# Reordering the last period of each cross-attention tile, and splitting the last output product and the first rotation across a stage boundary

## What was changed

In the last period of every tile the second score product comes ahead of the transposes of the next latents, the second value product ahead of the latents' value product, and that product waits for the copy of the turned latents alone (xt_ready) instead of the two copies behind it as well. VectorE takes the row maxima before it scales the output of the batch before. In the last tile the key/value columns of the first self-attention product come first and its query columns are split in three around the last value products and transposes; VectorE makes the rotation's terms and GpSimd their sum still in phase A. Half of the last output product (6 of 12 products) runs in phase A, half in layer 0 ahead of the first turn, and its sum is added to x there. Buffers that live across the boundary share memory with the rotation's and the mask stage's buffers.

```diff
+PROJECT_BEGUN = NKT * G // 2
...
         def _(pe):
             def v_latents(t):
                 out = next_bank(t - 1, 28)
-                pe.wait_ge(m_evac, m_xt(t) + 1)
+                pe.wait_ge(xt_ready, t + 1)
...
-            def next_qkv():
+            def next_columns(out, lo, hi):
+                for c in range(DC):
+                    mm = pe.matmul(out, xnT[:, c], early["w_qkv"][:, c, lo:hi], start=(c == 0), stop=(c == DC - 1))
+                return mm
+
+            def next_kv():
                 pe.wait_ge(kv_evac, kv(NT - 1, 27) + 1)
                 pe.wait_ge(n1["xnT"], 1)
                 pe.wait_ge(early_in, 16 * EARLY_LOADS)
-                self_qkv(pe, psKV[:, 0], psKV[:, 1], xnT, early["w_qkv"]).then_inc(qkv_filled, 1)
+                next_columns(psKV[:, 1, 0:2 * AKV], AQ, AQ + 2 * AKV)
+
+            def next_q(lo, hi):
+                return next_columns(psKV[:, 0, lo:hi], lo, hi)
...
+            def begin_project(t):
+                pe.wait_ge(m_evac, m_proj(t))
+                project_columns(pe, psM, OT, WoT, 0, PROJECT_BEGUN)
...
                     turn_probs(t, j, 1)
+                    scores(t, j, 1)
                     if j == TB - 1:
                         next_turn() if last else xt(t + 1)
-                    scores(t, j, 1)
                     values(t, j, 0)
...
                     else:
+                        values(t, j, 1)
                         if not last:
                             v_latents(t + 1)
-                        values(t, j, 1)
-                        if not last:
                             q(t + 1, 0)
+                        if last:
+                            next_kv()
                         turn_probs(t, j, 2)
                         turn_probs(t, j, 3)
                         if last:
-                            next_qkv()
+                            next_q(0, AQ // 2)
...
             over_tiles(pe, body)
+            next_q(AQ // 2, 3 * AQ // 4)
             turn_out(NT - 1, TB - 1)
-            project(NT - 1)
+            next_q(3 * AQ // 4, AQ).then_inc(qkv_filled, 1)
+            begin_project(NT - 1)
...
         def _(dve):
             def evac_xt(t):
...
-                dve.tensor_copy(xnT[:].rearrange("p c q -> p (c q)"), psM)
+                dve.tensor_copy(xnT.rearrange("p c q -> p (c q)"), psM).then_inc(xt_ready, 1)
                 dve.tensor_copy(xnK[:, :, :, 0], clast[:, :, bass.ts(t, TB)])
                 dve.tensor_copy(xnK[:, :, :, 1:TAIL], psM.rearrange("p (c j q) -> p c j q", c=DC, j=TB))\
                    .then_inc(m_evac, 1)
...
                 for j in range(TB):
-                    if j:
+                    if 0 < j < TB - 1:
                         evac_out(t, j - 1)
                     row_max(t, j, 0)
                     if j == TB - 1:
+                        evac_out(t, j - 1)
                         topk(t, j - 1, 8)
                         evac_ot(t, j - 1)
...
                     if j == TB - 1 and last:
                         topk(t, j, 3)
+                        topk(t, j, 4)
                         evac_out(t, j)
-                        topk(t, j, 4)
                         evac_ot(t, j)
+                        rope_terms(dve, 0, 0, bridge["lanes"], ps, early["cos"], early["sin"], qkv_filled, bridge["rope_terms"])
...
             over_tiles(dve, body)
-            add_projected(NT - 1)
...
+def project_columns(pe, out, OT, WoT, lo, hi):
+    for n in range(lo, hi):
+        mm = pe.matmul(out, OT[:, n // G, n % G].rearrange("p j q -> p (j q)"), WoT[:, n, :],
+                       start=(n == 0), stop=(n == NKT * G - 1))
+    return mm
+
+def rope_terms(dve, t, u, lanes, ps, cos, sin, filled, done):
...
+def rope_sum(pool, t, u, lanes, terms_ready, roped):
...
 def layer0(...):
...
+            def end_last_project():
+
+                project_columns(pe, high(LANES - 1), OT_last, WoT, PROJECT_BEGUN, NKT * G).then_inc(bridge["m_filled"], 1)
...
             def turn_qk(t, u):
+                if isinstance(t, int) and t == 0:
+                    end_last_project()
                 pe.wait_ge(s["roped"], t + 1)
...
             def spread_k(t, u):
...
+                if isinstance(t, int) and t == 0:
+                    add_last_projected()
+
+            def add_last_projected():
+
+                dve.wait_ge(bridge["m_filled"], M_FILLS)
+                dve.tensor_tensor(x_tile(NT - 1), x_tile(NT - 1), high(LANES - 1), ALU.add)
```

More of the change, by code:

```diff
@@ L53 @@
 EH, EW = 8, 256
+M_FILLS = 6 * NT
 def wait(eng, sem, value):
@@ L87, in build_program @@
         qkv_filled = sem("l0_qkv_filled")
+        bridge = {"posT": sb("posT", [P, DC, NT * P]), "lanes": sb("lanes", [P, LANES, 2, 1024]),
+                  "m_filled": sem("m_filled"), "rope_terms": sem("l0_rope_terms"), "roped": sem("l0_roped")}
         ps = ctx.enter_context(nc.psum_tensor("psLane", [P, LANES, 1024], F32))
@@ L91, in x_tile, with phase_a @@
             return X[:, bass.ts(t, D)]
-        phase_a(nc, a, X, mask, ident, neghalf, x_tile, ps, early, early_in, square_in, n1, qkv_filled)
-        phase_rest(nc, a, X, mask, ident, neghalf, x_tile, ps, early, early_in, square_in, n1, qkv_filled)
-def phase_a(nc, a, X, mask, ident, neghalf, x_tile, ps, early, early_in, square_in, n1, qkv_filled):
+        phase_a(nc, a, X, mask, ident, neghalf, x_tile, ps, early, early_in, square_in, n1, qkv_filled, bridge)
+        phase_rest(nc, a, X, mask, ident, neghalf, x_tile, ps, early, early_in, square_in, n1, qkv_filled, bridge)
+def phase_a(nc, a, X, mask, ident, neghalf, x_tile, ps, early, early_in, square_in, n1, qkv_filled, bridge):
     ctx = ExitStack()
@@ L105, in sem @@
             return ctx.enter_context(nc.semaphore(name))
-        WqT = sb("WqT", [P, DC, NKT * G * P])
-        WkT = sb("WkT", [P, DC, KW])
+        from_lanes = bridge["lanes"][:].rearrange("p u a n -> p (u a n)")
+        from_posT = bridge["posT"][:].rearrange("p c n -> p (c n)")
+        wq, wk, wo, ot = DC * NKT * G * P, DC * KW, NKT * G * D, KW * G
+        WqT = from_lanes[:, 0:wq].rearrange("p (c n) -> p c n", c=DC)
+        WkT = from_lanes[:, wq:wq + wk].rearrange("p (c n) -> p c n", c=DC)
+        xn = from_lanes[:, wq + wk:wq + wk + D]
         WvT = sb("WvT", [P, DC, KW])
-        WoT = sb("WoT", [P, NKT * G, D])
+        WoT, OT = bridge_output(bridge)
+        xnT = from_posT[:, wo + ot:wo + ot + D].rearrange("p (c q) -> p c q", c=DC)
         clast = sb("clast", [P, DC, B])
         hid = sb("hid", [P, TB, DC, CTX])
-        xn = sb("xn", [P, D])
-        xnT = sb("xnT", [P, DC, P])
         QT = sb("QT", [HD, KVH, TB, G * L])
@@ L135, in phase_a @@
         O = sb("O", [P, KW])
-        OT = sb("OT", [P, NKT, G, TB, L])
         work = sb("work", [P, DC, CTX])
@@ L161, in phase_a @@
                   "rstd": rstd[:].unsqueeze(1)}
-        xn0 = xn[:].unsqueeze(1)
+        xn0 = xn.unsqueeze(1)
         clast_in = sem("clast_in")
@@ L166, in phase_a @@
         table_in = sem("table_in")
-        adapter_step = sem("adapter_step")
-        band_step = sem("band_step")
+        setup_step = sem("setup_step")
+        xt_ready = sem("xt_ready")
         x0_in = sem("x0_in")
@@ L200, in phase_a @@
         o_evac = sem("o_evac")
-        m_filled = sem("m_filled")
+        m_filled = bridge["m_filled"]
         m_evac = sem("m_evac")
@@ L256, in _ @@
             sp.dma_start(hid[:, 0, :, 0:CTX], a["ctxT"][0]).then_inc(ctx_in[0], 16)
-            sp.dma_start(WkT[:], a["WkT"]).then_inc(wk_in, 16)
+            sp.dma_start(WkT, a["WkT"]).then_inc(wk_in, 16)
             sp.dma_start(shifted, a["shifted"]).then_inc(table_in, 16)
@@ L289, in _ @@
             sp.dma_start(x_v[:, 1:2], a["x"][:, 1:2]).then_inc(x1_in, 16)
-            sp.dma_start(WoT[:], a["WoT"]).then_inc(wo_x_in, 16)
+            sp.dma_start(WoT, a["WoT"]).then_inc(wo_x_in, 16)
             sp.dma_start(x_v[:, 2:NT], a["x"][:, 2:NT]).then_inc(wo_x_in, 16)
@@ L457, in _ @@
             over_tiles(pool, body)
+            rope_sum(pool, 0, 0, bridge["lanes"], bridge["rope_terms"], bridge["roped"])
         @block.tensor
@@ L609, in project @@
                 pe.wait_ge(m_evac, m_proj(t))
[L610 to L613, removed]
+                project_columns(pe, psM, OT, WoT, 0, NKT * G).then_inc(m_filled, 1)
+            def begin_project(t):
+                pe.wait_ge(m_evac, m_proj(t))
+                project_columns(pe, psM, OT, WoT, 0, PROJECT_BEGUN)
             pe.wait_ge(zero_done, 4)
@@ L812, in body @@
                         act.wait_ge(n1["xt"], 1)
-                        act.activation(xnT[:].rearrange("p c q -> p (c q)"), psM, ACT.Copy).then_inc(n1["xnT"], 1)
+                        act.activation(xnT.rearrange("p c q -> p (c q)"), psM, ACT.Copy).then_inc(n1["xnT"], 1)
                     exps(t, j, 1)
@@ L861, in norm @@
                 wait(dve, m_filled, m_xt(t - 1) + 1 if not (isinstance(t, int) and t == 0) else 0)
```

(70 more changed lines are left out.)

## The program it belongs to

```python
x = x + L0_xattn(layernorm(x), ctx, Wq, Wk, Wv, Wo)
x = x + L0_attn(layernorm(x), wq, wk, wv, wo)      # rotary q and k, causal, 32 heads, 8 KV heads
x = x + L0_ffn(layernorm(x), weight, bias, lora_A, lora_B, ...)
...
def L0_xattn(latents, context, Wq, Wk, Wv, Wo):
    hidden = concatenate([context, latents], axis=1)         # 257 + 32 rows
    q, k, v = latents @ Wq.T, hidden @ Wk.T, hidden @ Wv.T   # 16 query heads, 4 KV heads, 96 wide
    attn = softmax(einsum('bkgqd,bksd->bkgqs', q, k) / sqrt(96))
    return einsum('bkgqs,bksd->bkgqd', attn, v).reshape(...) @ Wo.T
```

## Where the time went without the edit

| | |
|---|---|
| median of 3 runs | 2057.27 us (2054.42 to 2059.32) |
| profiled execution, its time / its span | 2057.11 us / 2055.3 us |
| TensorE busy, share of the span | 2000.9 us, 97% |
| VectorE, ScalarE, GpSimd busy | 64%, 39%, 43% |
| mean granted TensorE clock | 0.994 |
| phase A, from the span's start | to about 1452 us |

### Its profile

The page is one execution under the profiler, slowest core; times in us unless marked ns, Lnnn a source line. Parts: engine busy times, 40 slices in busy tenths (PEclk is TensorE's granted clock), DMA queues, the critical chain, the costliest instruction groups (busy, mean ns, idle before and its releaser), DMA issues. The chain is left out here.

```text
span 2055.3 us, 40252 instructions
## 1 busy us (share of the span) xinstructions
PE 2000.9 (97%) x12580; PEld 1634.0 (80%) x12580; DVE 1314.1 (64%) x4424; ACT 793.9 (39%) x2206; POOL 880.0 (43%) x1515
## 2 busy tenths in 40 slices
PE   9999999999999999999999999999899999888998
PEld 7989889898988989888898988988566666575775
DVE  5846648385574937558493764847476767667885
ACT  3444435344443434444343443534222232223332
POOL 5544636345453634545354363534233333223432
PEclk9999999999999999999999999999899999999999
DMA  7100001000000101001000100001100000000000
GB/s 291 42 26 26 31 15 32 24 31 25 25 31 15 41 15 33 23 25 31 24 32 15 34 21 25 31 18 72 47 1 1 1 0 0 31 1 21 17 21 26
DMA packets 28064, 62.77 MB, mean 31 GB/s; under 512 B 14257, under 2 KB 15473, under 8 KB 27042
## 3 DMA queue, kind: packets, MB, share of 16 engines
q1 hardware_dynamic: 27938, 61.46, 9.0%
HBM read 54.00 MB, written 4.29 MB: 28 GB/s over the span
## 5 line engine op out<-in xcount | busy, mean ns | idle before, releaser
L772 ACT ACTIVATE probs<-psLane,nmax 128x289 f32<-128x289 f32 x256 | 126.0, 497 | 469.9 <-DVE nmax L894 469.9
L934 DVE MAX8 top<-work 128x8 f32<-128x257 f32 x512 | 180.1, 413 | 2.7
L484 PE MATMUL psLane<-xnT,WqT 128*128 128x128 f32 x1536 | 179.5, 275 | 0.4 <-ACT QT L761 0.4
L484 PEld LDWEIGHTS psLane<-xnT,WqT 128*128 128x128 f32 x1536 | 176.9, 192 | 0.9 <-ACT QT L761 0.6
L919 DVE TENSOR_TENSOR X<-X,psLane 128x512 f32 (+1 forms) x16 | 11.0, 688 | 252.2 <-PE psLane L611 252.2
L611 PE MATMUL psLane<-WoT,OT 128*128 128x512 f32 x384 | 170.5, 601 | 1.4 <-DVE OT L914 1.4
L747 ACT ACTIVATE w_o<-psLane 128x384 f32<-128x384 f32 (+1 forms) x256 | 113.4, 450 | 90.4 <-PE psLane L537 89.3
L363 POOL TENSOR_TENSOR KT<-w_qkv 128x128 f32<-128x128 f32 x64 | 29.2, 456 | 273.1 <-ACT w_qkv L719 273.1
L557 PE MATMUL psLane<-KT,QT 96*128 96x289 f32 x512 | 146.0, 406 | 0.0
L611 PEld LDWEIGHTS psLane<-WoT,OT 128*128 128x128 f32 x384 | 73.6, 193 | 87.8 <-issue 86.1
L338 POOL TENSOR_TENSOR tails<-probs,unit 128x66 f32<-128x66 f32 x128 | 38.1, 298 | 242.8 <-ACT probs L772 208.5
(11 more groups left out here) (244 smaller groups left out, 5140.7 us busy)
## 6 DMA issues: line engine op xcount, KB each, us to landing
hid<-in_ctxT SPq DMA_DIRECT2D x64, 514.0 KB, 3.5
y<-X SPq DMA_DIRECT2D x16, 256.0 KB, 2.0
X<-in_x SPq DMA_DIRECT2D x1, 3584.0 KB, 21.2
WqT<-in_WqT SPq DMA_DIRECT2D x4, 768.0 KB, 8.5
Vtail<-Vlat SPq DMA_DIRECT2D x128, 24.0 KB
WoT<-in_WoT SPq DMA_DIRECT2D x1, 3072.0 KB, 13.2
w_qkv<-in_w_qkv SPq DMA_DIRECT2D x2, 1536.0 KB, 6.9
w_ffn<-in_w_ffn SPq DMA_DIRECT2D x2, 1024.0 KB, 7.0
```

The lines of the kernel that those rows point to most:

```text
L484: mm = pe.matmul(out[:, P * r:P * r + P], WqT[:, c, w:w + P], xnT[:, c, :], start=(c == 0), stop=(c == DC - 1))
L772: act.activation(probs[:, g, :], psS[:, g % 2, 0:S], ACT.Exp, bias=nmax[:, g:g + 1], scale=XSCALE, accum_out=rsum[:, j % 2, g:g + 1]).then ...
L934: ins = dve.max(top[step // 2][:, c, :], src[:, c, :] if step == 1 else work[:, c, :])
```

## On the chip

The edit saved 1.2% of the run time.

| | before | after |
|---|---|---|
| median (runs) | 2055.99 us (4) | 2031.08 us (4; 2029.66 to 2032.38) |
| ratio after / before | | 0.9877, 95% interval 0.9861 to 0.9892 |
| profiled execution, time / span | 2057.11 / 2055.3 us | 2032.26 / 2030.3 us |
| TensorE busy | 2000.9 us, 97% | 1990.6 us, 98% |
| first transposes of the last tile's last period | 1422.30 us | 1408.22 us |

The four runs before are the three of the profile before and one more. The predicted 2033 us was 2 us off. By the last two lines of the table the changed kernel leads by 14.1 us when the last period of the last tile begins, and by 26.4 us once layer 0 runs; in the profiled executions 25.0 us of that reach the end.

What follows compares the result with a forecast made beforehand. The prediction took TensorE to set the pace of the cross-attention stage and to bound what follows. Savings of 12 us (tiles), 7 us (boundary idle time) and 5 us (clock) sum to 24 us: 2033 us, range 2024 to 2043 us.

Steps and rivals of the forecast that it cites:

- 0.8 us in each of 15 tiles, 12 us in all: Last period of all tiles but the last: 0.52 us copy wait plus estimated 0.3 us stretched transposes saved, 12 us.
- 7 us of idle time at the boundary: End of cross-attention: split products and early rotation fill TensorE's idle 1.31, 1.45 and 4.41 us, saving about 7 us.
- 5 us from the clock: Same boundary: without idle time, most of the output product's 3.1 us and part of the 5.35 us query product return.
- The gain stays to the end: After the boundary: what follows is bound by TensorE, so the whole 24 us gain is kept.
- The way to a slower kernel: Last periods: later attention-output store delays its transposes over 0.8 us per tile, low clock stays; about 2065 us; slower 0.03.

## Looking back

### Why the prediction was right

The change made the kernel 24.9 us faster (2055.99 to 2031.08 us). The main cause is that TensorE, which sets the pace of the cross-attention, lost a wait of half a microsecond in 15 of 16 tiles: with the moves of the last period alone the kernel took 2040.46 us against 2053.96 us, 13.5 us less. The rest is the boundary between cross-attention and self-attention: with its part alone the kernel took 2043.32 us, 10.6 us less. The parts sum to 24.1 us, which is the whole within the noise. That the predicted 24 us came so close is partly luck: 12 us were counted for either part, and the first gave a little more, the second a little less.

- *0.8 us in each of 15 tiles, 12 us in all: the size was right, part of the reason was not.* In mid-kernel, from the last product ahead of the output's transposes to the next tile's query product, a tile took 8.22 us before (708.39 to 716.61 us) and 7.33 us after (701.34 to 708.67 us), 0.89 us less. The prediction made it up from the 0.52 us wait for the copies and an estimate of 0.3 us for transposes stretched by late exponentials. The runs put it otherwise. Taking the maxima ahead of the output's scaling, which ends the stretching, is worth 0.14 us a tile, since the transposes of the output then start 0.24 us later. What was missing is the hidden part of the wait: with the product waiting for all three copies again the trace showed 0.40 us of idle time, but the tile became 0.68 us longer, and the last period began 10.25 us later (the kernel took 2040.39 us). About 0.07 us is left for the new order of the products. Whether the signal behind the first copy would have done as much in the old order was not tested. A product that need not wait starts before the record of the one ahead of it has ended: a record of 0.52 us is followed by the next product after 0.35 us. The Trainium skill says of such records ("Perfetto Trace Analysis", section "Tensor Engine Instruction (MATMUL, LD_WEIGHTS)") that the end shown for a TensorE instruction is computed from its size, not observed. The trace agrees: that record reaches 0.17 us past the start of the next product.
- *7 us of idle time at the boundary: right.* TensorE's waits in that stretch sank from 10.4 to 2.5 us, 7.9 us: the three that were named (1.31, 1.45 and 4.41 us, 7.2 us in all) are gone, and of the smaller ones some went and some came. The prediction gave two reasons for the largest, the 4.41 us until the rotation was summed: half of the output product runs behind the boundary, and the rotation is made ahead of it. The first is enough: with the rotation put back behind the boundary but the product split, the first turn began at 1430.64 us against 1430.72 us; the sum is done 1.9 us before it. With the rotation ahead but the whole product in phase A, 2.3 us came back, since GpSimd's clearing and ScalarE's spreading of the values then stood in the path (a wait of 2.79 us for them).
- *5 us from the clock: about 4 us in the profiled executions.* Before, the low clock cost 3.1 us in the output product (13.60 against 10.46 us), 1.7 us in the query product (5.35 against 3.70 us) and 2.1 us in the short products between them, 6.9 us. After, it cost 2.9 us in short products further on, in 10 us granted 0.66: they took 7.68 us from start to start, where the kernel with the rotation put back, at the full clock, took 4.76 us beside a wait. The prediction took the low clock to vanish with the idle time. In this execution it moved and cost less than half; in three of the four variants that kept the split product it was not there. So 4.0 us belongs to this pair of executions and is no fixed price.
- *The gain stays to the end: nearly.* Of 26.4 us at the start of layer 0, 25.0 us arrive. In the profiled execution the output products of layer 1 take 631 ns on average instead of 603 ns, 64 of them 1.8 us; with the rotation put back they took 602 ns, so it need not be the change's own.
- *The way to a slower kernel was that the later scaling of the attention output holds up its transposes: it exists and is small.* It costs 0.24 us a tile, less than the earlier maxima save.

### What to carry to other kernels

Where one engine sets the pace, look for a short wait that recurs in every tile and for the copy that it really needs: in the new order a signal behind the first of three copies was worth 0.68 us a tile, more than the 0.40 us of idle time shown without it. Across a stage boundary, keep back work of the pacing engine that is ready, and let it run while the other engines start up; what such work covers (here the rotation) need not be moved as well. Count the kept-back work and the moved rotation as one gain, not two.

### What the runs showed of the hardware

- Idle time shown ahead of a TensorE product is less than what the wait costs: 0.40 us shown, 0.68 us lost. Of the difference, 0.17 us is the overlap of records that is lost (a record of 0.52 us, the next product after 0.35 us), 0.11 us the product itself (2.69 against 2.58 us to the next).
- The low clock does not belong to a place in the program. The output product took 13.60 us in the kernel before and 10.57 us with the periods' moves alone, though waits of 1.72, 0.80 and 1.45 us stood ahead of it there too; there the clock had fallen earlier (0.50 granted from 1414 to 1417 us, behind the wait of 1.72 us) and was back. Five kernels share the boundary with the split product and have the same waits of 0.5 and 1.2 us behind the first query products. Behind these, two were granted 0.50 in single microseconds, the level of 1.2 GHz (the changed kernel and the one with the boundary's part alone), and three 1.00 (those that wait for all three copies, scale the output first, or rotate in layer 0). What decides between them stays open. The Trainium skill names the same two levels and says of the slow stretch at a kernel's start that its length varies from run to run ("TensorE: Matmul & The Clock Gate", section "What's actually happening"). These runs show a variation between executions far behind the start: four executions of the changed kernel had mean granted clocks of 0.996 to 0.998 and times from 2029.66 to 2032.38 us.
